# A transformer layer on eight cores: the down projection as products of seven, and the residual terms summed earlier

### What does this kernel compute?

```python
def attn_ref(x, ...):
    ...                                    # attention over 44 offsets, gated
    x = x + out * gate @ w_out             # d_r1: the residual after attention
    xn2 = rmsnorm(x, norm2_scale)
    x = x + silu(xn2 @ w_ffn_gate) * (xn2 @ w_ffn_up) @ w_ffn_down   # [1024 -> 2816 -> 1024]
    return x

def ffn_ref(x, ...):
    ...                                    # 1024 -> 4096 -> 4096 -> 4096
    return (h @ w3_w.T) * w3_s             # d_o1

xn = layernorm(x)
return x + attn_ref(xn, ...) + ffn_ref(xn, ...)
```

### Which lines change?

The down projection becomes `down(n)`, n = 0 to 7: each takes two 128-channel blocks of the output and half of the tokens, as seven products of 11 matmuls of 512 columns, 616 matmuls in all. VectorE makes three forms of each half of the hidden activations in new tiles and one in place (`h_form`), and sums of the weight blocks for every pair of groups (`down_sums`, `down_sum_late`). ScalarE copies three partial products of each group to SBUF. The weights come in four loads of 1,408 KB in place of eight of 704 KB. The three residual terms are summed in 16 tiles of 128x1024 beside the units (`partial_sum`, called in units 1 to 17), through one pair of buffers `s_ps`; the sum goes back to `d_o1`, and the down projection loads this one term, in 32 tiles of 128x512.

```diff
         def unit(n):                                   # VectorE
...
+            if 2 <= n <= 17:
+                partial_sum(2 * (n - 2) + 1)
             both("C11", "P2", "P1", pW, s_pc[0])
...
             both("C22", "P7", "P5", Z, s_pc[1])
             v.wait_ge(v_g, vu(n, "C22u"))
             out("C22", s_pc[1][1][:, :])
+            if 1 <= n <= 16:
+                partial_sum(2 * (n - 1))
...
+        def partial_sum(m):
+            if m % 2 == 0:
+                v.wait_ge(q_pa, 16 * (m // 2 + 1))
+            else:
+                v.wait_ge(v_ps, m)
+            v.wait_ge(q_pb, 16 * (m + 1))
+            v.tensor_add(s_ps[0][:, :], s_ps[0][:, :], s_ps[1][:, :]).then_inc(v_ps, 1)
...
+        for tile in range(16):                         # SyncE's queue
+            hf, oc = tile // 8, tile % 8
+            cs = slice(hf * 1024, (hf + 1) * 1024)
+            if tile:
+                s.wait_ge(q_ps, 16 * tile)
+            s.dma_start(s_ps[0][:, :], d_o1.ap()[oc][:, cs]).then_inc(q_pa, 16)
+            s.dma_start(s_ps[1][:, :], d_r1.ap()[oc][:, cs]).then_inc(q_pb, 16)
+            s.wait_ge(v_ps, 2 * tile + 1)
+            s.dma_start(s_ps[1][:, :].rearrange("p (b t) -> p b t", b=2),
+                        x_in.ap().rearrange("b p c t -> p c b t")[:, oc, HB + 2 * hf:HB + 2 * hf + 2, :]).then_inc(q_pb, 16)
+            s.wait_ge(v_ps, 2 * tile + 2)
+            s.dma_start(d_o1.ap()[oc][:, cs], s_ps[0][:, :]).then_inc(q_ps, 16)
...
+        def down(n):                                   # TensorE
+            q, th = n // 2, n & 1
+            of = {k: wd[q & 1][:, i * 1408:(i + 1) * 1408] for i, k in enumerate(("A11", "S3", "A22", "A12"))} | dsum
+            Z, Y, W = pZd[th], pY[th], pW[th]
...
+            t.wait_ge(q_wd[q & 1], 16 * (q // 2 + 1))
+            if n >= 2:
+                t.wait_ge(v_d, entry(n - 2, "C21") + 1)
+            product(Z, "A11", "B11")
+            if n == 0:
+                p2()
+            t.wait_ge(v_ds, 4 * q + 1)
+            if n < 2:
+                t.wait_ge(v_ht, 4 * th + 1)
+            product(Y, "S1", "T1")
+            t.wait_ge(v_ds, 4 * q + 2)
+            t.wait_ge(a_d, ad(n, "P1"))
+            if n < 2:
+                t.wait_ge(v_ht, 4 * th + 3)
+            product(Z, "S2", "T2", start=False)
+            p3() if n == 0 else p2()
...
+            product(Z, "S3", "T3", start=False)
...
+            if n < 2:
+                t.wait_ge(v_ht, 4 * th + 4)
+            t.wait_ge(v_d, entry(n, "C22") + 1)
+            product(Z, "A22", "T4", start=False)
...
+        def down(n):                                   # VectorE
+            q, th = n // 2, n & 1
+            if n == 0:
+                h_form(0, "T1")
+                h_form(0, "T2")
+                h_form(0, "T3")
+                pre(n, "C22")
+                h_form(0, "T4")
+                fin(n, "C22")
+                h_form(1, "T1")
+                pre(n, "C11")
+                h_form(1, "T2")
+                fin(n, "C11")
+                h_form(1, "T3")
+                pre(n, "C12")
+                fin(n, "C12")
+                h_form(1, "T4")
+                pre(n, "C21")
+                fin(n, "C21")
+                return
+            pre(n, "C11")                              # rl += the ScalarE copy of a partial product
+            pre(n, "C22")
+            fin(n, "C11")                              # rl += the PSUM bank
+            fin(n, "C22")
+            if th and q < 3:
+                down_sums(q + 1)
+            pre(n, "C12")
+            fin(n, "C12")
+            if th and q < 3:
+                down_sum_late(q + 1)
+            pre(n, "C21")
+            fin(n, "C21")
...
-            elif kind == "fd":                         # VectorE, before
-                i = n_fd & 1
-                preadd(n_fd)
-                v.wait_ge(t_p, G + 1)
-                if n_fd >= 2:
-                    v.wait_ge(q_out[i], 16 * (n_fd // 2))
-                v.wait_ge(v_pre, 2 * n_fd + 2)
-                v.tensor_add(s_os[i][:, :], p_f[G & 1][:, :], s_rl[i][:, :]).then_inc(v_p, 1)
-                n_fd += 1
```

More of the change, by code:

```diff
@@ L80, in build_nc @@
     wf_in = din("wf_in", [11, 128, 4096])
-    wd_in = din("wd_in", [8, 128, 22 * 128])
+    wd_in = din("wd_in", [4, 128, 4 * 11 * 128])
     cst_in = din("cst_in", [128, C_N])
@@ L231, in build_nc @@
     st4 = ExitStack()
[L232 to L235, removed]
+    sb(st4, "s_under_hatt", [128, 3 * 11 * 512 + 512], BF16)
     s_hatt = sb(st4, "s_hatt", [128, 22 * OWN], BF16)
@@ L238, in build_nc @@
     s_pc = [[sb(st4, f"s_pc{k}{w}", [128, 512], F32) for w in range(2)] for k in range(3)]
+    s_SD = sb(st4, "s_SD", [128, 3 * 1408], BF16)
+    st4.close()
+    sb(st4, "s_under_ps", [128, 3 * 11 * 512 + 512 + 22 * OWN + 3 * 1024 + 6 * 1024], BF16)
+    s_ps = [sb(st4, f"s_ps{i}", [128, 1024], F32) for i in range(2)]
     st4.close()
     st2.close()
+    st7 = ExitStack()
+    s_HT = [sb(st7, f"s_HT{i}", [128, 3 * 11 * 512], BF16) for i in range(2)]
+    sb(st7, "s_under_pd", [128, 22 * OWN], BF16)
+    s_pd = [sb(st7, f"s_pd{i}", [128, 512], F32) for i in range(3)]
+    s_rl = [sb(st7, f"s_rl{i}", [128, 512], F32) for i in range(6)]
+    st7.close()
     st5 = ExitStack()
@@ L247, in build_nc @@
     xq = s_xn2[:, :].rearrange("p (j h q t) -> p j h q t", j=4, h=2, q=4)
+    hq = s_hatt[:, :].rearrange("p (j h q t) -> p j h q t", j=11, h=2, q=4)
+    HT = [{f: s_[:, i * 5632:(i + 1) * 5632].rearrange("p (j t) -> p j t", j=11) for i, f in enumerate(("T1", "T2", "T4"))}
+          for s_ in s_HT]
+    dsum = {f: s_SD[:, i * 1408:(i + 1) * 1408] for i, f in enumerate(("S1", "S2", "S4"))}
+    wd = [s_slab[:, 5632:11264], s_slab[:, 0:5632]]
+    rl = [x[:, :] for x in s_rl] + [s_slab[:, 11264:12288].bitcast(F32)]
     sg = [s_sg[:, i * 512:(i + 1) * 512] for i in range(4)]
@@ L281, in build_nc @@
     pW = [p_f[1][:, 0:512], p_f[1][:, 512:1024]]
+    pZd = [p_o[0][:, :], p_sr[0][:, :]]
     q_cst, q_x, q_wm = sem("q_cst"), [sem(f"q_x{i}") for i in range(2)], [sem(f"q_wm{i}") for i in range(8)]
@@ L304, in build_nc @@
     q_wo, q_gT, q_xnb, q_r1 = sem("q_wo"), [sem(f"q_gT{i}") for i in range(2)], sem("q_xnb"), sem("q_r1")
-    q_fl = [sem(f"q_fl{i}") for i in range(2)]
-    q_out = [sem(f"q_out{i}") for i in range(2)]
+    q_wd = [sem(f"q_wd{i}") for i in range(2)]
+    q_rl, q_os = [sem(f"q_rl{i}") for i in range(7)], [sem(f"q_os{i}") for i in range(7)]
+    q_pa, q_pb, q_ps, v_ps = sem("q_pa"), sem("q_pb"), sem("q_ps"), sem("v_ps")
     t_stat, t_gm, t_f, t_h, t_p = sem("t_stat"), sem("t_gm"), sem("t_f"), sem("t_h"), sem("t_p")
@@ L313, in build_nc @@
     v_r = sem("v_r")
-    v_r1, v_xn2, v_pre = sem("v_r1"), sem("v_xn2"), sem("v_pre")
+    v_r1, v_xn2 = sem("v_r1"), sem("v_xn2")
+    t_d, a_d, v_d, v_pd, v_ds, v_ht = sem("t_d"), sem("a_d"), sem("v_d"), sem("v_pd"), sem("v_ds"), sem("v_ht")
     a_sq, a_m2, a_ln, a_ev, a_sig = sem("a_sq"), sem("a_m2"), sem("a_ln"), sem("a_ev"), sem("a_sig")
@@ L499, in build_nc @@
     n_slab += 11
[L500 to L503, removed]
     evac = [(v_p, G + 1) for G in range(len(sched))]
@@ L523, in slab_free, with fins, td, ad @@
             return (t_p, slab_last[sl] + 1)
-        if sl < N_W3 + 11:
-            return (t_g, tu(2 * (sl - N_W3) + 1, "P4", 1))
-        return (t_p, slab_last[sl] + 1)
+        return (t_g, tu(2 * (sl - N_W3) + 1, "P4", 1))
+    NG = 8
+    N_RL = 7
+    def fins(n):
+        return ("C22", "C11", "C12", "C21") if n == 0 else ("C11", "C22", "C12", "C21")
+    def td(n, what):
+        late = ("P1", "P2", "P5", "P6", "P3", "P7", "P4") if n == 0 else ("P1", "P5", "P6", "P2", "P7", "P3", "P4")
+        return 7 * n + late.index(what) + 1
+    def ad(n, what):
+        return 3 * n + ("P1", "P5", "U2").index(what) + 1
+    def entry(n, what):
+        return 4 * n + fins(n).index(what)
+    def place(e):
+        n, what = e // 4, fins(e // 4)[e % 4]
+        return 2 * (n // 2) + int(what[1]) - 1, 2 * (n & 1) + int(what[2]) - 1
+    PIECE = {"C11": "P1", "C22": "P5", "C12": "U2"}
+    pd_end = {}
+    for e in range(4 * NG):
+        what = fins(e // 4)[e % 4]
+        pd_end[e] = pd_end.get(e - 1, 0) + (1 if what in PIECE else 0)
     G_of = {(k, f, oc): i for i, (k, f, oc, _) in enumerate(sched)}
@@ L839, in unit, with product, p2, p3 @@
                 product(w, Z[w], "A22", "T4", start=False)
+        def down(n):
+            q, th = n // 2, n & 1
+            of = {k: wd[q & 1][:, i * 1408:(i + 1) * 1408] for i, k in enumerate(("A11", "S3", "A22", "A12"))} | dsum
+            Z, Y, W = pZd[th], pY[th], pW[th]
+            def product(bank, what, form, start=True):
+                for j in range(11):
+                    if form[0] == "T":
+                        src = HT[th][form][:, j, :] if form != "T3" else hq[:, j, 0, 2 * th + 1, :]
+                    else:
+                        src = hq[:, j, int(form[1]) - 1, 2 * th + int(form[2]) - 1, :]
```

(167 more changed lines are left out.)

### What did one profiled run look like?

The page is one execution under the profiler, slowest core; times in us unless marked ns, Lnnn a source line. Parts: engine busy times, 40 slices in busy tenths (PEclk is TensorE's granted clock), DMA queues, the critical chain, the costliest instruction groups (busy, mean ns, idle before and its releaser), DMA issues.

```text
span 3303.8 us, 46777 instructions; the slowest of 8 cores (3281.7 to 3303.8 us)
## 1 busy us (share of the span) xinstructions
PE 3153.9 (95%) x15888; PEld 1446.5 (44%) x15888; DVE 2011.4 (61%) x2618; ACT 1015.3 (31%) x1832; POOL 195.4 (6%) x373
## 2 busy tenths in 40 slices
PE   5999999999997999999999999799998889999999
PEld 2444444444443444444444444344444434444444
DVE  3433288877776777768887777567765013466533
ACT  3544343323322332333432332233322001244400
POOL 0000000000000000000000000000000000000000
PEclk8999999999998999999999999999999989999999
DMA  8852466577678667765557776866677865522188
GB/s 182 222 153 100 122 116 124 117 150 145 145 153 210 143 134 147 146 154 117 117 119 152 148 158 142 220 132 135 134 146 186 194 149 169 140 42 49 31 221 240
DMA packets 234566, 479.36 MB, mean 145 GB/s; under 512 B 35920, under 2 KB 154080, under 8 KB 226400
## 3 DMA queue, kind: packets, MB, share of 16 engines
q0 software_dynamic: 53136, 222.85, 39.0%
q1 hardware_dynamic: 178544, 243.04, 24.3%
q10 hardware_dynamic: 2656, 10.49, 1.0%
HBM read 595.54 MB, written 96.23 MB: 209 GB/s over the span
## 4 chain that ended last, share of the span: by engine, by line
PE 79%; DMA 10%; DVE 5%; issue 3%; ACT 2%; SPq 1%; DVEq 0%; ACTq 0%; POOL 0%; POOLq 0%
PE p_f L698 42%; PE p_f L674 10%; PE p_f L874 8%; PE p_gm L566 8%; PE p_f L793 3%; PE p_o L752 2%; PE p_o L793 2%; PE p_sr L793 1%; DMA s_slab<-h_in 1%; DMA s_kvt<-d_kv 1%; DMA s_slab<-w_in 1%; DMA s_x<-x_in 1%; DMA d_gT<-s_gd 1%; DMA s_R<-d_hid 1%; SPq L1706 1%
## 5 line engine op out<-in xcount | busy, mean ns | idle before, releaser
L698 PE MATMUL p_f<-s_F,s_slab 128*128 128x512 bf16 x4784 | 1068.6, 381 | 17.3 <-DVE s_slab L1124 6.8
L698 PEld LDWEIGHTS p_f<-s_F,s_slab 128*128 128x128 bf16 x4784 | 461.2, 98 | 555.2 <-issue 28.0
L698 PE MATMUL p_f<-s_F,s_blk 128*128 128x512 bf16 x2384 | 535.9, 381 | 14.2 <-DMA s_F<-d_frm 9.2
L698 PEld LDWEIGHTS p_f<-s_F,s_blk 128*128 128x128 bf16 x2384 | 229.7, 98 | 285.1 <-issue 23.3
L566 PE MATMUL p_gm<-s_wm,s_xa 128*128 128x512 bf16 x1408 | 314.0, 385 | 23.8 <-ACT s_kv L1352 15.8
L874 PE MATMUL p_f<-s_R,s_slab 128*128 128x512 bf16 x1024 | 228.3, 385 | 28.4 <-DMA s_slab<-w_in 17.5
L674 PE MATMUL p_f<-s_blk,s_slab 128*128 128x512 bf16 x944 | 224.0, 382 | 15.4 <-DVE s_stA L1095 8.5
L566 PEld LDWEIGHTS p_gm<-s_wm,s_xa 128*128 128x128 bf16 x1408 | 138.8, 99 | 198.0 <-issue 37.7
L1452 ACT ACTIVATE s_stA<-s_tm,s_cst 128x512 bf16<-128x512 f32 x188 | 134.8, 722 | 272.1 <-DVE s_tm L1174 171.9
L1023 DVE TENSOR_REDUCE s_acc<-s_prod 128x256 f32<-128x1792 f32 x64 | 207.2, 3238 | 0.0
L1157 DVE TENSOR_TENSOR s_tm<-p_f,s_tm 128x512 f32<-128x512 f32 x64 | 44.2, 691 | 204.6 <-PE p_f L698 199.1
(11 more groups left out here) (183 smaller groups left out, 3464.6 us busy)
## 6 DMA issues: line engine op xcount, KB each, us to landing
s_slab<-h_in POOLq DMA_DIRECT2D x171, 512.0 KB, 7.1
s_ksp<-d_kv SPq DMA_DIRECT2D x192, 256.0 KB, 6.1
s_blk<-h_in POOLq DMA_DIRECT2D x85, 512.0 KB, 6.6
s_slab<-w_in POOLq DMA_DIRECT2D x54, 512.0 KB, 6.5
s_F<-d_frm SPq DMA_DIRECT2D x10, 1920.0 KB, 21.1
d_hid<-s_stA SPq DMA_DIRECT2D x32, 512.0 KB, 3.3
s_slab<-w_in POOLq DMA_DIRECT2D x16, 1024.0 KB, 16.1
d_frm<-s_stA SPq DMA_DIRECT2D x30, 384.0 KB, 3.5
```

Source lines behind the costliest of these rows:

```text
L698: mm = t.matmul(bank, wt[:, j * 128:(j + 1) * 128], s_F[i // 16][form][:, j * 512:(j + 1) * 512], start=(start and j == 0), stop=(j == 15) ...
```

### What were the times without the change?

| | |
|---|---|
| median of 3 runs | 3,320.05 us (3,307.74 to 3,672.53) |
| profiled execution, its own time | 3,305.35 us |
| its span on the slowest core | 3,303.8 us (cores: 3,281.7 to 3,303.8) |
| TensorE (PE) busy | 3,153.9 us, 95% |
| VectorE (DVE) busy | 2,011.4 us, 61% |
| ScalarE (ACT) busy | 1,015.3 us, 31% |
| mean granted clock of TensorE | 0.981 to 0.985 of full speed |
| DMA | 479.36 MB, mean 145 GB/s |
| down projection, line 874 from `s_hatt` | 704 matmuls, 153.8 us |

### Faster or slower?

New time over old: 1.0185, so slower.

| | before | after |
|---|---|---|
| median of runs | 3,313.89 us (4 runs) | 3,402.31 us (4 runs) |
| ratio, after to before | | 1.0185, 95% interval 1.0138 to 1.0232 |
| profiled execution, its own time | 3,305.35 us | 3,366.41 us |
| its span, slowest core | 3,303.8 us | 3,364.8 us |
| TensorE busy | 3,153.9 us | 3,161.3 us |

The account below looks back on a forecast made before the run. TensorE was taken to bound the gate-and-up stage and the down projection. Terms of about -19 + 9 + 92 - 2 = +80 us on runs of about 3,308 to 3,320 us gave 3,392 us, range 3,335 to 3,445.

Parts of the forecast that it names:

- the round's term: Gate-and-up units: fifteen serial rounds of 18.4 us and one x load, 281 us, where 189 us were: +92 us.
- the adds fit by themselves: Gate-and-up units: two adds of 1.23 us fit beside 7.5 us of VectorE work per unit, by arithmetic.
- serial transfers are the length of the round: Residual sums: each tile is one serial round trip in one pair of buffers, VectorE waiting for transfers; 18.4 us.
- The smaller down projection: Down projection: 704 matmuls become 616, at 0.218 us each, -19 us.
- the waits at the start: Start of the down projection: TensorE waits for forms of the hidden activations, and second group's forms queue; +9 us.
- the junction: Junction into the down projection: the first transfer exposed there costs less, perhaps -2 us.
- The forms of 5,632 columns: Start of the down projection: one form of the hidden activations on 5,632 bf16 columns takes about 3.1 us.
- The rival of the prediction: Residual sums: fast transfers make a 13 us round, hidden by VectorE's slack; about 3,309 us; within 2% had 0.29.

### Why was the prediction right: the outcome and its size?

The main cause of the slower time is the serial round of the residual sums (the 16 tiles in which the three residual terms are added beside the gate-and-up units). Each tile passes through one pair of buffers (two loads, add, load of x, add, store), every step waits for the one before, and VectorE performs its two adds of each tile between the drains of the gate and up units. A round lasted 17.65 us and a unit needs 12.1 us of TensorE, so the unit stage went from 279.8 to 358.4 us. VectorE waited 80.7 us for the transfers at its adds, and TensorE 63.6 us for the drains behind them. With two sets of three buffers and the same adds and bytes it took 291.7 us, and the kernel ran at 0.997 of the time before (0.992 to 1.002) in place of 1.0185.

- **Direction and size.** Forecast was 3,392 us, 80 us more than before. The traces show +61 us, and the ratio is 1.0185 (1.0138 to 1.0232); the executions behind it lie at 3,366 to 3,376 us, inside the range of 3,335 to 3,445 and below the middle. Of the 19 us between +80 and +61, the round's term was 13.4 too high, 5.0 are the earlier start of the units in the trace after the change, which the change does not explain, and 0.6 are the down projection. The chance of 0.65 for more than 2% slower was high: the interval lies across 2%.
- **The round, the step that was mis-sized.** The term was +92 us: 18.4 us a round, 281 us for 15 rounds and one load of x, where 189 us had been. Measured are 17.65 us a round, 269.8 us from the start of the first add to that of the last, and +78.6 us for the stage. The parts: the pair of loads was put at 7 us and took 5.5; x 5, took 4.9; the store 3.5, took 3.0 (medians; the mean round is longer since single loads took up to 8.8 us). The load of x had taken 12.2 us in the crowded last stage of the kernel before; the prediction rightly did not take that over. The Trainium skill, "DMA: Bandwidth & Descriptors", section "Anatomy of one DMA — SWDGE (gpsimd) path", puts a transfer at about 2.0 us plus its bytes at 436 GB/s; worked out from it, an estimate, 512 KB take 3.2 us. The store agrees (3.0 us), the load of x does not (4.9 us), and the measurement decides. Both ran on SyncE's queue, and the fit is for transfers issued from GpSimd.
- **That the adds fit by themselves.** The prediction said that two adds of 1.23 us fit beside VectorE's work. With the adds kept and their transfers gone the unit stage took 286.2 us, against 279.5 without both: 6.7 us of cost where none was counted. VectorE was busy as long as in the changed kernel, so its load is not the main cause.
- **That serial transfers are the length of the round.** With the transfers kept and no add in the kernel, a round still took 18.0 us on the slowest core (16.7 to 18.0 on the eight; 17.3 to 18.8 with the adds). The units then ran at full pace until the last one, where VectorE waited 28.9 us for the chain to end; the kernel's ratio was 1.0008. The same bytes beside the units slowed none of their matmuls. So it takes both to lose the 78.6 us: the serial chain, and VectorE waiting for each step of it ahead of a drain. The chain alone, with one wait at its end, made the stage 307.5 us.
- **The smaller down projection.** -19 us for 88 fewer matmuls, +9 us for the waits at the start and -2 us at the junction made -12; measured are -12.6 us, and that they agree so well is in part luck. TensorE's busy time fell by 153.7 - 136.8 = 16.9 us, not 19. The waits at the start are 8.0 us, close to the 9; the 2.9 us that TensorE waited here before the change, 2.6 of them for the first output's sum, which stood behind a load of x, are gone, a little more than the 2 forecast; the tail after the last matmul fell by 0.8 us. Not foreseen were two products at a lower clock after the long waits, 3.1 us in sum; without them the busy time would have fallen by about 20. The forms of 5,632 columns took 3.09 us, as forecast. That 3.1 does not follow from 1.22 us for 2,048 columns alone, which in proportion gives 3.4; it does with the 0.69 us that 1,024 columns took in the units of the kernel before, 0.53 us for each 1,024 more.
- **The gain that is hidden in the loss.** With neither adds nor transfers of the residual sums the whole kernel ran at 0.9935 of the time before (0.9912 to 0.9957), so the down projection by products of seven, with one residual load in place of three, is worth about 0.65%. The changed kernel has that gain inside its 61 us of loss.

The rival of the prediction, a round of 13 us hidden by VectorE's slack, would have given about 3,309 us. It failed on the landing times: 5.5 + 4.9 + 3.0 us of transfers and 2.5 us of adds are 15.9 us at the medians alone.

What stays open: with two sets of buffers the unit stage is 12.2 us longer than without the sums, and 6.7 us of that answer to the adds alone. The other 5.5 us were not taken apart. TensorE's waits for VectorE's drains were 6.1 us without the sums, 14.6 with the adds alone and 19.3 with two sets, and VectorE waited 6.6 us for loads of x; but these are single cores, and between the cores the stage differs by as much (286.2 to 288.4 us with the adds alone, 288.6 to 294.2 with two sets). Nor was it measured what sets the landing times, such as 4.9 us for a load of x against 3.0 for a store of the same size.

### What carries over to other kernels?

When work is moved "beside" a busy stage, do not compare its busy time with the idle share. Write down the round that one buffer goes through, every landing and every wait in it, and compare that with the period of the stage: here 2.5 us of VectorE per tile fitted easily, and the 17.65 us round did not fit in 12.1 us. An engine that takes its instructions in order and waits between its drains for a transfer passes the wait on: in the round shown VectorE idled 4.17 us for a load, and TensorE 3.09 us for the drain behind it. A second set of buffers, all operands of a tile loaded together one set ahead, took back 67 of 79 us; the Trainium skill, "DMA: Bandwidth & Descriptors", section "Rules for kernel authors", says the same in general terms: issue the transfer early and wait on its semaphore late.

### What did the runs show of the hardware?

- A dependent chain of 512 KB transfers on one queue took 16.7 to 18.0 us for a pair of loads, a load and a store, 2.1 MB, with no computation in it, on the eight cores of one execution. That is about 120 GB/s, while the down projection of the kernel before moved 261 GB/s, with several transfers in flight.
- After 3.09 us without a product TensorE ran the next eight matmuls in 2.95 us, and after 5.08 us in 3.57 us, in place of 1.89; from 3,003.4 to 3,009.0 us, behind the second hole, the granted clock was 0.50, the level of 1.2 GHz. Over the unit stage it fell to 0.91. In the rounds this cost nothing by itself: the chain through them holds transfers and adds only.
- 33.6 MB of transfers beside the units left the units' matmuls where they were: 266.5 us from first to last in one kind of product, 266.6 us without them.
